# VectorE's long 16-bit comparisons made as two instructions of half the columns each, in a graph network kernel that ranks and scatters edges

**Profiler page.** One profiled execution on the slowest core, in us unless ns is written; L12 is line 12 of the kernel. 1 busy time (PEld: TensorE's weight loads), 2 busy tenths in 40 slices (PEclk: granted clock), 3 DMA queues, 4 the chain that ended last, 5 costly groups with the idle time before them and its releaser, 6 DMA issues.

```text
span 3957.7 us, 63127 instructions
## 1 busy us (share of the span) xinstructions
PE 2767.7 (70%) x20446; PEld 1988.9 (50%) x20446; DVE 2395.6 (61%) x4644; ACT 1877.8 (47%) x6123; POOL 1943.5 (49%) x1876
## 2 busy tenths in 40 slices
PE   3343566374756647565608572999999999999998
PEld 2112343142433324343305340777877777788888
DVE  7575688264745646565409880455555555688887
ACT  0232347263645546455408451455554455566664
POOL 5786606635444354454660475577777777100000
PEclk8555667687888878787859775999999999999999
DMA  3655513534343343433550596999999999777771
GB/s 118 197 163 157 154 34 98 172 92 140 102 132 110 100 136 109 125 120 106 160 158 1 175 282 206 316 342 347 357 341 339 339 345 341 232 222 222 222 222 58
DMA packets 551829, 751.11 MB, mean 190 GB/s; under 512 B 192202, under 2 KB 427806, under 8 KB 551498
## 3 DMA queue, kind: packets, MB, share of 16 engines
q1 hardware_dynamic: 422458, 439.00, 37.4%
q0 software_dynamic: 96160, 291.60, 19.9%
q10 hardware_dynamic: 32880, 16.39, 1.4%
HBM read 500.16 MB, written 246.06 MB: 189 GB/s over the span
## 4 chain that ended last, share of the span: by engine, by line
PE 54%; another core or an unknown queue 16%; DVE 10%; issue 9%; ACT 9%; DMA 0%; DVEq 0%; SPq 0%; ACTq 0%
PE bank L1622 10%; PE bank L1649 9%; PE bank L1045 9%; PE bank L1631 5%; PE bank L1026 5%; PE bank L1640 4%; PE bank L940 4%; ACT row_base L694 3%; ACT work L733 3%; PE bank L1616 2%; DVE parts L849 2%; PE bank L1997 1%; PE bank L987 1%; DVE qm L1341 1%
## 5 line engine op out<-in xcount | busy, mean ns | idle before, releaser
L615 POOL DMA_INDIRECT table_s<-ring,place x1612 | 1753.0, 1087 | 833.4 <-issue 452.1
L733 ACT CAST work<-bank 128x392 bf16<-128x392 f32 x784 | 361.3, 498 | 753.4 <-remote 508.2
L1026 PE MATMUL bank<-xres 128*128 128x98 bf16 x3136 | 263.8, 219 | 645.7 <-issue 320.5
L694 ACT ACTIVATE row_base<-row_base 128x196 f32<-128x196 f32 x1414 | 495.8, 355 | 195.0 <-DVE row_base L786 147.9
L786 DVE TENSOR_TENSOR row_base<-bank,among_all 128x784 f32<-128x784 f32 x202 | 196.1, 971 | 621.3 <-remote 346.2
L1026 PEld LDWEIGHTS bank<-xres 128*128 128x128 bf16 x3136 | 182.6, 103 | 737.3 <-issue 339.9
L1045 PE MATMUL bank<-parts,work 128*128 128x384 bf16 x2401 | 503.2, 368 | 0.0
L1684 ACT COPY exT<-bank 128x384 f32<-128x384 f32 x596 | 268.6, 483 | 452.9 <-PE bank L1640 219.9
L1622 PE MATMUL bank<-kT,G 128*128 128x512 f32 (+2 forms) x1192 | 477.1, 509 | 3.0 <-ACT kT L1677 2.5
L1649 PE MATMUL bank<-kv_rows,exT 128*128 128x129 f32 x3576 | 476.0, 279 | 0.5 <-issue 0.2
L1725 DVE TENSOR_REDUCE gmax<-bank 128x1 f32<-128x384 f32 (+1 forms) x400 | 301.1, 753 | 235.5 <-PE bank L1622 155.8
(11 more groups left out here) (299 smaller groups left out, 4088.9 us busy)
## 6 DMA issues: line engine op xcount, KB each, us to landing
kv_rows<-table_s SPq DMA_DIRECT2D x196, 816.0 KB
ring<-in_kv SPq DMA_DIRECT2D x278, 512.0 KB
kv_rows<-table_s SPq DMA_DIRECT2D x204, 408.0 KB, 4.0
ring<-in_kv POOLq DMA_DIRECT2D x124, 512.0 KB
table_s<-ring,place POOLq DMA_INDIRECT x1612
G<-G_dram SPq DMA_DIRECT2D x400, 64.0 KB
G_dram<-gst ACTq DMA_DIRECT2D x50, 256.0 KB
x_dram<-xres ACTq DMA_DIRECT2D x5, 640.0 KB
```

Of the source, the lines that this page charges most:

```text
L615: pool.indirect_dma_start(out=m["table_s"], out_offset=bass.IndirectOffsetOnAxis(ap=m["place"][0:n, i, k:k + 1], axis=0), in_=m["ring"][0: ...
L694: last = nc.scalar.activation(at, at, ACT.Identity, accum_out=m["place_f"][:, i % 2, h * STREAMS // 2 + k:h * STREAMS // 2 + k + 1])
L733: nc.scalar.copy(m["blocks"][:, t % 2, :, at:at + 4 * GN].rearrange("p h (g w) -> p g h w", w=GN), m["bank"][4 + e % 2][:, 0:4 * GW].rearr ...
L1026: last = pe.matmul(m["bank"][4 + e % 2][:, g * GW:(g + 1) * GW], m["hot_l"][:, k, x * 4 + g, :], m["hot_w"][:, k, x * 4 + g, :], start=(g ...
```

**Timings so far.**

| what | value |
|---|---|
| time, median of 3 | 3205.29 us (3205.01 to 3205.69) |
| profiled execution: span | 3957.7 us |
| PE busy | 2767.7 us (70%), 20446 matmuls |
| VectorE (DVE) busy | 2395.6 us (61%), 4644 instructions |
| ScalarE (ACT) busy | 1877.8 us (47%), 6123 instructions |
| GpSimd (POOL) busy | 1943.5 us (49%), 1876 instructions |
| indirect DMAs of `table_s`, on POOL | 1612, 1753.0 us in all |
| chain that ended last | PE 54%, "another core or an unknown queue" 16%, DVE 10%, issue 9%, ACT 9% |

**Computes.**

```python
edge_index = jnp.stack([src, dst])
h = jnp.maximum(_layernorm(x), 0.0)
x = x + gcn(h)          # h @ W_lin @ W_gcn, times dinv[src] * dinv[dst], segment_sum over dst, layernorm, relu
h = jnp.maximum(_layernorm(x), 0.0)
q = (h @ Wq + bq)       # one row per node, 4 heads
k = (edge_attr_128 @ Wk + bk); v = (edge_attr_128_n2 @ Wv + bv)   # one row per edge
score = einsum('ehd,ehd->eh', q[edge_index[0]], k) * scale
attn = segment_softmax(score, edge_index[0])
x = x + segment_sum(v * attn, edge_index[0]) @ Wo + bo
```

**Patch.** The comparison of `tile_hots`, the wide one of `degree_hots` (`hot_p`), and both of `edge_hots` are issued as two instructions over half the streams or columns each. Values, buffers and semaphores are the same; the semaphore is still raised by the last instruction. In `edge_hots` the halves of `hot_l` and `hot_w` alternate. The narrower comparison of `degree_hots` (`hot_t`) stays whole.

```diff
@@ -127,6 +127,7 @@
 ROWS_EVERY = 23 / 8
 AHEAD = {"l1_summed": 2}
 FUSED = 1
+HOT_PARTS = 2
 assert USED <= COLS and COLS % (2 * SC) == 0 and COLS % HC == 0 and HOT_STEPS == 2 * NT + 1 and PAD_KEY // P >= TILES
 assert TILES < KW and 4 * GW <= 512 and GROUPS_T % HC == 0 and HOTS_K % 2 == 0 and 2 * KW_NODES >= 8 + 7 and N // 8 * 8 <= N < P * P
 assert (STEPS - POOL_STEPS[1]) * ROWS_EVERY <= STILES and STILES % 2 == 0 and GW % 2 == 0
@@ -393,9 +394,12 @@
 
 def tile_hots(m, dve, i):
 
-    dve.tensor_tensor(m["among"][i % AMONG].rearrange("p (s t w) -> p s t w", s=STREAMS, w=2),
-                      m["ruler"][:, :].rearrange("p (a t w) -> p a t w", a=1, w=2).to_broadcast([P, STREAMS, STILES // 2, 2]),
-                      in_pairs(m["keys_t"][:, i, :, :], STILES), ALU.is_equal).then_inc(m["hot_ready"], 1)
+    n = STREAMS // HOT_PARTS
+    for k in range(0, STREAMS, n):
+        last = dve.tensor_tensor(m["among"][i % AMONG].rearrange("p (s t w) -> p s t w", s=STREAMS, w=2)[:, k:k + n, :, :],
+                                 m["ruler"][:, :].rearrange("p (a t w) -> p a t w", a=1, w=2).to_broadcast([P, n, STILES // 2, 2]),
+                                 in_pairs(m["keys_t"][:, i, k:k + n, :], STILES), ALU.is_equal)
+    last.then_inc(m["hot_ready"], 1)
 
 
 def part_base(m, dve, c, part):
@@ -845,10 +849,11 @@
             need(dve, m["deg_summed"], j - 1)
             if j == 0:
                 dve.wait_ge(m["planes_stored"], 32)
-            for hot_n, which, n in ((m["hot_p"], 0, P), (m["hot_t"], 1, NT)):
-                last = dve.tensor_tensor(hot_n[:, k, :, :].rearrange("p c (n w) -> p c n w", w=2),
-                                         m["iota_l"][:, 0:n].rearrange("p (a n w) -> p a n w", a=1, w=2).to_broadcast([P, HC, n // 2, 2]),
-                                         in_pairs(m["of_node"][which][:, j * HC:(j + 1) * HC, :], n), ALU.is_equal)
+            for hot_n, which, n, parts in ((m["hot_p"], 0, P, HOT_PARTS), (m["hot_t"], 1, NT, 1)):
+                for x in range(0, HC, HC // parts):
+                    last = dve.tensor_tensor(hot_n[:, k, x:x + HC // parts, :].rearrange("p c (n w) -> p c n w", w=2),
+                                             m["iota_l"][:, 0:n].rearrange("p (a n w) -> p a n w", a=1, w=2).to_broadcast([P, HC // parts, n // 2, 2]),
+                                             in_pairs(m["of_node"][which][:, j * HC + x:j * HC + x + HC // parts, :], n), ALU.is_equal)
             last.then_inc(m["deg_hot"], 1)
 
         def starts(i):
@@ -901,11 +906,14 @@
             if j > 1:
                 dve.wait_ge(m["group_summed"], quad_event(j - 2, QUADS - 1) + 1)
             keys = m["edge_keys"][:, b % 2, :, :]
-            dve.tensor_tensor(m["hot_l"][:, k, :, :].rearrange("p c (n w) -> p c n w", w=2),
-                              m["iota_l"][:, :].rearrange("p (a n w) -> p a n w", a=1, w=2).to_broadcast([P, HC, P // 2, 2]),
-                              in_pairs(keys[:, at:at + HC, :], P), ALU.is_equal)
-            last = dve.tensor_tensor(m["hot_w"][:, k, :, :].rearrange("p c (n w) -> p c n w", w=2), m["ruler_w"][:, :, :].rearrange("p c (n w) -> p c n w", w=2),
-                                     in_pairs(keys[:, P + at:P + at + HC, :], GW), ALU.is_equal)
+            n = HC // HOT_PARTS
+            for x in range(0, HC, n):
+                dve.tensor_tensor(m["hot_l"][:, k, x:x + n, :].rearrange("p c (n w) -> p c n w", w=2),
+                                  m["iota_l"][:, :].rearrange("p (a n w) -> p a n w", a=1, w=2).to_broadcast([P, n, P // 2, 2]),
+                                  in_pairs(keys[:, at + x:at + x + n, :], P), ALU.is_equal)
+                last = dve.tensor_tensor(m["hot_w"][:, k, x:x + n, :].rearrange("p c (n w) -> p c n w", w=2),
+                                         m["ruler_w"][:, x:x + n, :].rearrange("p c (n w) -> p c n w", w=2),
+                                         in_pairs(keys[:, P + at + x:P + at + x + n, :], GW), ALU.is_equal)
             last.then_inc(m["hots_ready"], 1)
 
         def add_up(t):
```

**Predicted.** The prediction took GpSimd, with TensorE close behind, to set the ranking stage's end, and the attention stage to stay as it is. It summed 3205 - 57 + 25 = 3173 us, 8 times in 10 between 3115 and 3238 us.

**Effect.** The edit saved 1.6% of the run time.

| | before | after |
|---|---|---|
| time, median of 4 | 3205.15 us (3203.89 to 3205.69) | 3153.81 us (3152.35 to 3154.49) |
| ratio | 1 | 0.9837, 95% interval 0.9825 to 0.9849 |
| span of the profile | 3957.7 us (stretched), 3200.3 us in a second profile | 3152.3 us |

The first profile of the kernel before was 750 us longer than its timed runs.

What follows compares the result with a forecast made beforehand.

Steps and rivals of the forecast that it cites:

- What bounds the kernel: Ranking stage: GpSimd, 181 us in the stretch shown, sets its end, with TensorE (185 us, partly at reduced clock) close behind.
- What the change removes: Ranking stage: indirect DMAs of GpSimd wait for the comparison under way; about 110 us of waiting halved, 55 to 60 leave.
- What is given back: Ranking stage: TensorE's and VectorE's own loops, close behind GpSimd, take back part of the gain, put at 25 us.
- VectorE's price: Ranking stage: 695 added VectorE instructions at about 0.1 us fixed, up to 70 us more, within VectorE's slack beside GpSimd.
- The other side: VectorE sets the pace of most ranking steps; half or more of 70 us appears, about 3240 us; chance of slower 0.30.

**Why the prediction was right, and where its sum was off.**

**What bounds the kernel: right, and more simply so than I wrote.** The prediction took GpSimd, with TensorE close behind, to set the end of the ranking stage. In profiles as long as the timed runs GpSimd sets the start of the attention stage: from about 100 us on it issues indirect DMAs with gaps of 0.30 us, and the attention's first load of `table_s` waits for the first 1088 of rows (136 steps of eight). Its first matmul comes some 10 us after the 1088th has ended (1764.5 and 1775.1 us before, 1717.9 and 1729.0 after), and TensorE has then been idle for 87 us. In seven profiles of kernels between 3152 and 3239 us, the span less the end of that DMA is 1433.0 to 1435.8 us. The ranking steps run beside it: from 700 to 1100 us TensorE was busy 358.7 us in both kernels, and only near their end does GpSimd hold them up (three waits for keys, 12.8 us, before; none after).

**What the change removes: the mechanism was right, and it is the main cause.** The prediction said that an indirect DMA waits until the VectorE comparison under way ends. Such a DMA takes 0.97 us when it meets none. Of the 490 row DMAs that waited in the kernel before, 482 end 0.90 to 0.96 us after the end of a VectorE instruction (one that ended at 907.74 us gives 908.66; after the change, half a comparison that ended at 907.12 gives 908.05). Over the first 1088 row DMAs this waiting, the duration over 0.965 us, summed to 253.9 us before and 209.0 us after. These 44.9 us are all but 1.7 us of the 46.6 us by which the 1088th ended earlier (the DMAs of keys waited 3.5 us less, and GpSimd's gaps grew by 1.6 us), and that end moved the span from 3200.3 to 3152.3 us. The opposite holds as well: with 695 two-element comparisons added and none cut, the waiting rose by 38.5 us and the kernel took 3243.8 us; with as many pieces as in the change but cut 1 to 15 (1 to 7 for the tiles), it rose by 37.5 us and the kernel took 3235.7 us. With the halves of the edge comparisons in another order it took 3157.7 us. So the gain comes from the shorter length of what a DMA has to wait out, not from the number of instructions, which costs, nor from one order. How much of it arrives hangs on when GpSimd asks and on which end lets it in.

The Trainium skill, page "SBUF — State Buffer", section "Who interferes with whom", states that a VectorE instruction with two SBUF inputs contends with a GpSimd instruction that reads SBUF, and that the order of issue decides which of the two blocks. The trace agrees for row DMAs that start within an instruction with two different SBUF inputs (470 of 494 waited in the kernel before); of those that start within one with an input in PSUM 344 of 346 did not. The order of issue does not explain the DMAs that later comparisons still pass over (below). The same section reports that such a two-input operation was not seen to stall a DMA and infers a reason; for the indirect DMAs of this kernel the traces show the contrary, and they decide.

**The size of that term was off twice, and the errors partly cancelled.** The prediction reckoned 0.12 us of waiting over 937 DMAs, 110 us, and halved it to 57. The waiting was 253.9 us over 1088 DMAs, 0.23 us each. The prediction's mean was over all 1612, of which the last 524 waited 0.07 us each, and came from a profile stretched by stalls: in it the first 1088 waited 159 us (0.15 us each), and only 270 of them at all, against 490. And the waiting fell by 18%, not by half. Of the 253.9 us about 54 were spent at other VectorE instructions than the comparisons (57 after the change); at the comparisons, the narrower one of the degrees among them, 198 us became 150. "Half as long a comparison means half the wait" would hold for requests that fall anywhere. Here they are in step with the comparisons: the DMA after one that was let go at a comparison's end asks some 1.23 us later, often in the next comparison. In the stretch from 700 to 1100 us the mean wait of those that waited did fall, from 0.52 to 0.30 us, but the share of DMAs that waited rose, from 48% to 54%. In the first 304 row DMAs, mostly before the edge comparisons begin, only 7 us were gained (98.1 to 90.7), in the next 608 38 us (133.0 to 94.8), and in the rest nothing (22.9 to 23.6), where no comparison runs any more.

**What is given back: wrong.** The prediction let TensorE's and VectorE's loops take back 25 us. They took back nothing that the traces show: GpSimd's gaps before the 1088th row DMA sum to 380 us before and 382 after, and its wait for VectorE's starts of the key lists grew from 1.2 to 2.7 us only. The step that failed is that these loops and GpSimd share one end. VectorE's price was real: two more cuts take 0.14 us more from start to start (2.02 us for the two edge comparisons before, 2.16 for the four pieces), 0.07 us each or 49 us in all, not 70; and it lay in time that VectorE had: it was busy 94% before and 97% after. So 57 - 25 = 32 us were forecast and 51 measured. The removed term measured 45 us, less than 57; the forecast fell short by the term given back, not by the one removed. That the removed term came so near is luck in part: the waiting was put at less than half its size, and its fall at nearly three times its share.

**The other side: not taken with two parts, and with four only in small part.** That VectorE sets the pace was priced at 3240 us. With every comparison in four parts the time is 3210.7 us. In its profile, of an execution of 3226.8 us, VectorE gives the starts of the key lists 13 us later than in the kernel before, and GpSimd's other gaps are as before; the rest is waiting, 240.7 us, of which 109 us fall on 70 DMAs that pass over one or more ends of comparisons. So even there it is not mainly VectorE's pace that eats the gain. Of one, two and four parts, two is the fastest; others were not measured.

**What to carry to other kernels.**

When GpSimd issues many indirect DMAs, compare their mean duration with the shortest one: the difference may be waiting for VectorE instructions that read two SBUF operands. Cutting the long ones in two shortened it here, where VectorE was not the engine that sets the pace; cutting them in four did not. Do not size such a gain by assuming random arrivals, and not comparison by comparison: engines that run in step shift the wait from one instruction to the next, and even short instructions that are added can cost as much as the cut brings. Before summing, find the event that gates the next stage (here the 1088th DMA) and ask which engine reaches it last.

**What was not expected of the hardware.**

- An indirect DMA can be passed over. With comparisons in four parts one took 3.49 us across nine of them, most of them 0.27 or 0.34 us from start to start, and the longest took 5.65 us. 46 of the 70 that were passed over came within 0.025 us after the start of a comparison. But 129 others that came so were let go at its end and 21 at once, and after the change three of 3.26 to 3.28 us came 0.17 us into a half comparison. What decides was not isolated.
- Other VectorE instructions hold an indirect DMA as well, and the longest waits are at those that the change leaves whole. In the second profile of the kernel before, a sum over 128x3200 of float32, with the tile comparison behind it, made one DMA take 4.78 us:

```profile
487.60 3.47 DVE L890 TENSOR_TENSOR acc<-acc,dinv 128x3200 f32<-128x3200 f32 x1
488.07 4.78 POOL L615 DMA_INDIRECT table_s<-ring,place  x1 [0.30 <-issue]
491.00 0.95 DVE L396 TENSOR_TENSOR among_all<-ruler,keys_t 128x1568 bf16<-128x1568 bf16 x1
...
491.88 0.95 DVE L786 TENSOR_TENSOR row_base<-bank,among_all 128x784 f32<-128x784 f32 x1
```

- 695 instructions of two elements cost 38 us though the engine that issues them was not the one that set the pace, and nearly all of it (38.5 us) was waiting on GpSimd.
- The contention goes the other way too, but is small: of the 24 narrower edge comparisons (L907) that start within 0.06 us of an indirect DMA in the kernel before, 19 take some 0.05 us longer than the usual 0.97 us.
